# Position-term table from 64-row products on two halves of the array, in an attention and experts kernel

**Trace summary.** How to read it: one execution, slowest core, us unless ns; L and a number is a source line. 1 busy time by engine, 2 the same in 40 slices (tenths; PEclk the granted TensorE clock), 3 DMA queues, 4 the chain that set the end, 5 groups by cost and what they waited for, 6 DMA issues and landing times. The chain is left out here.

```text
span 2534.5 us, 30620 instructions
## 1 busy us (share of the span) xinstructions
PE 2260.8 (89%) x11056; PEld 1650.2 (65%) x11056; DVE 1292.5 (51%) x2239; ACT 993.2 (39%) x1591; POOL 1420.8 (56%) x1007
## 2 busy tenths in 40 slices
PE   4799888999888998899998299998899999999997
PEld 3455555555455554555554188887788888888886
DVE  5556666667656766566673544553223323333232
ACT  2254444544445454444454122222333343343341
POOL 3166555666455665565567321213586777777863
PEclk8699999999999999999998599999899999999999
DMA  6444433535244342435410511202344544544542
GB/s 218 95 114 111 97 100 90 160 83 140 69 111 125 105 124 76 115 102 152 109 47 7 173 51 38 76 26 57 131 130 132 144 114 132 154 118 131 136 108 25
DMA packets 252870, 267.77 MB, mean 106 GB/s; under 512 B 120880, under 2 KB 212784, under 8 KB 245424
## 3 DMA queue, kind: packets, MB, share of 16 engines
q1 hardware_dynamic: 227344, 173.65, 26.1%
q0 software_dynamic: 25376, 92.17, 12.9%
HBM read 169.43 MB, written 96.13 MB: 105 GB/s over the span
## 5 line engine op out<-in xcount | busy, mean ns | idle before, releaser
L654 ACT ACTIVATE PT<-bank 128x512 f32<-128x512 f32 x768 | 455.7, 597 | 665.2 <-PE bank L886 638.9
L757 DVE TENSOR_REDUCE nm<-bank 128x1 f32<-128x512 f32 x768 | 518.8, 686 | 331.7 <-PE bank L867 330.1
L586 POOL TENSOR_TENSOR psum_acc<-psum_acc,PT 128x512 f32<-128x512 f32 x480 | 606.2, 1288 | 112.8 <-ACT PT L654 108.3
L1427 DVE TENSOR_TENSOR bank<-bank,gated 128x512 f32<-128x512 f32 x156 | 109.2, 700 | 558.6 <-PE bank L1461 558.4
L867 PE MATMUL bank<-K,Q 128*128 128x512 f32 x768 | 330.6, 446 | 58.7 <-DMA Q<-q_rows 36.8
L1119 POOL TENSOR_TENSOR ws_lo<-raw,ws_hi 128x2304 fp32r<-128x2304 f32 x57 | 304.2, 5348 | 130.1 <-ACT ws_hi L1210 129.7
L1461 PE MATMUL bank<-hT_hi,ws_hi 128*128 128x512 f32 x936 | 367.2, 392 | 6.9 <-DVE placed L1348 6.0
L1461 PE MATMUL bank<-hT_hi,ws_lo 128*128 128x512 f32 x936 | 368.9, 394 | 0.0
L1461 PE MATMUL bank<-hT_lo,ws_hi 128*128 128x512 f32 x936 | 368.4, 394 | 0.0
L586 POOL TENSOR_TENSOR psum_acc<-PT 128x512 f32<-128x512 f32 x96 | 129.5, 1355 | 385.5 <-ACT PT L654 382.5
L885 PE MATMUL bank<-Q,K 128*128 128x512 f32 x768 | 321.2, 418 | 21.6 <-DMA Q<-nmT 19.9
(11 more groups left out here) (178 smaller groups left out, 3162.4 us busy)
## 6 DMA issues: line engine op xcount, KB each, us to landing
g_rows<-g_flat SPq DMA_DIRECT2D x192, 128.0 KB, 2.5
Q<-q_rows SPq DMA_DIRECT2D x72, 256.0 KB, 4.6
k_rows<-staging SPq DMA_DIRECT2D x24, 512.0 KB, 3.1
q_rows<-staging SPq DMA_DIRECT2D x24, 512.0 KB, 3.1
K<-k_rows SPq DMA_DIRECT2D x12, 1024.0 KB, 8.0
g_skewed<-g_rows SPq DMA_DIRECT2D x192, 64.0 KB, 2.6
out<-ring SPq DMA_DIRECT2D x9, 768.0 KB, 3.5
w_hi<-w_split SPq DMA_DIRECT2D x33, 192.0 KB, 3.3
```

The costliest lines, as they stand in the source:

```text
L586: nc.gpsimd.tensor_tensor(psum_acc[:, j, :], slot(s[1] - 1) if kt == 1 else psum_acc[:, j, :], slot(s[1]), ALU.add).then_inc(sum_done, 1)
L654: nc.scalar.activation(PT[:, n % PT_BUFS, :], st_ps[n % ST_BANKS][:, :], ACT.Exp).then_inc(exp_done, 1)
L757: nc.vector.tensor_reduce(nm[:, i % 2, i // 2:i // 2 + 1], mx_ps[i % 2][:, :], AX.X, ALU.max, negate=True).then_inc(mx_done, 1)
L1427: nc.vector.tensor_tensor(u_ps[K % 2][:, :], u_ps[K % 2][:, :], gated[:, K % 2, :], ALU.mult).then_inc(hid_done, 1)
```

**Starting point.**

| what | value |
|---|---|
| median of 3 runs | 2542.63 us (2539.47 to 2547.58) |
| the profiled execution | 2536.29 us |
| its span | 2534.5 us |
| TensorE busy | 2260.8 us, 89% of the span |
| VectorE busy | 1292.5 us, 51% |
| ScalarE busy | 993.2 us, 39% |
| GpSimd busy | 1420.8 us, 56% |
| products of the table G | 288, median 393 ns each, from 26.3 to 1279.5 us |
| copies of G by ScalarE | 96, median 592 ns each |

**Reference program.**

```python
q = heads(x @ Wq + bq)
k = heads(x @ Wk + bk)
v = heads(x @ Wv + bv)
attn = jnp.einsum('bqd,bkd->bqk', q, k) / np.sqrt(HD)
Rh = _get_rel_pos(h, h, rel_h)
Rw = _get_rel_pos(w, w, rel_w)
rq = q.reshape(b * NH, h, w, HD)
rel_bias_h = jnp.einsum('bhwc,hkc->bhwk', rq, Rh)
rel_bias_w = jnp.einsum('bhwc,wkc->bhwk', rq, Rw)
attn = (attn.reshape(b * NH, h, w, h, w) + rel_bias_h[:, :, :, :, None] + rel_bias_w[:, :, :, None, :]).reshape(b * NH, hw, hw)
attn = jax.nn.softmax(attn, axis=-1)
out = jnp.einsum('bqk,bkd->bqd', attn, v)
```

**Patch.** Each group of 128 queries now gets its 512 table columns from products over 64 rows: heads 0 and 1 (rows 0 to 63) give 256 columns in one bank, heads 2 and 3 (rows 64 to 127) give 256 columns in the other. Two groups of queries share the two banks (a "double"), so a unit has two doubles of 12 products of 256 columns in place of four groups of 3 products of 512. `rel_g` is block-diagonal over two heads only. Both banks of a double must be free before its first product. ScalarE still makes four copies of 128x512 for a unit, now to two stretches of `g_flat` each. The doubles stand at slots 11 and 13, in place of 10, 11, 13 and 14; the store of the table is issued one slot earlier and the load of the skewed table two slots later.

```diff
-G_AT = (10, 11, 13, 14)
+G_AT = (11, 13)
...
             for t in range(QT):
-                n = at + G_AT[t]
-                put(("G", v, t), pe=n)
-                put(("hi", "G", v, t), act=n + 1)
+                n = at + G_AT[t // 2]
+                put(("G", v, *divmod(t, 2)), pe=n)
+                put(("hi", "G", v, *divmod(t, 2)), act=n + 1)
             put(("gout", v), sp=n + 1)
-            put(("gin", v), sp=n + 5)
+            put(("gin", v), sp=n + 8)
...
-        rel_g = sb("rel_g", [P, 2, 2, HG, REL + 1], F32R)
+        rel_g = sb("rel_g", [P, 2, 2, 2, REL + 1], F32R)
...
-                        nc.scalar.activation(g_flat[:, t, :], ps[:, :], ACT.Copy).then_inc(misc_hi, 1)
+                        to = g_flat[:, 2 * double:2 * double + 2, :].rearrange("p t (a n) -> p t a n", a=2)[:, :, :, pair * P:pair * P + P]
+                        nc.scalar.activation(to, ps[:, :].rearrange("p (t a n) -> p t a n", t=2, a=2), ACT.Copy).then_inc(misc_hi, 1)
...
-                            own = lambda a, j: rel_g[j * D:j * D + D, a, :, j, 0:REL]
+                            own = lambda a, j: rel_g[j * D:j * D + D, a, :, j % 2, 0:REL]
...
                 elif s[0] == "G":
-                    u, t = s[1:]
+                    u, double, pair = s[1:]
                     h = u % HALVES
-                    if t == 0:
-                        pe.wait_ge(misc_free, freed(("q", u)))
-                        if u == 0:
-                            pe.wait_ge(rel_ready, 1 + 2 * HG)
-                    cols = slice(t * P, t * P + P)
-                    split_mm(ps[:, :], [(staging[:, 0, h, cols], staging[:, 1, h, cols], wide(rel_g[:, 0]), wide(rel_g[:, 1]))]
-                             ).then_inc(misc_full, 1)
+                    if pair == 0:
+                        if double == 0:
+                            pe.wait_ge(misc_free, freed(("q", u)))
+                            if u == 0:
+                                pe.wait_ge(rel_ready, 1 + 2 * HG)
+                        continue
+                    both = (misc_ps[(MISC[s] - 1) % MISC_BANKS], ps)
+                    for t2 in range(2):
+                        t = 2 * double + t2
+                        cols, to = slice(t * P, t * P + P), slice(t2 * 2 * P, (t2 + 1) * 2 * P)
+                        for n, (a, c) in enumerate(((0, 0), (0, 1), (1, 0))):
+                            for heads in range(2):
+                                rows = slice(heads * 2 * D, (heads + 1) * 2 * D)
+                                last = mm(both[heads][:, to], staging[rows, a, h, cols], wide(rel_g[rows, c]), start=n == 0, stop=n == 2)
+                                if t2 == 1 and n == 2:
+                                    last.then_inc(misc_full, 1)
```

More of the change, by code:

```diff
@@ L95, in timetable @@
     for t in range(QT):
-        put(("G", 0, t), pe=z + 10 + t)
-        put(("hi", "G", 0, t), act=z + 11 + t)
+        put(("G", 0, *divmod(t, 2)), pe=z + 10 + t // 2 * 2)
+        put(("hi", "G", 0, *divmod(t, 2)), act=z + 11 + t // 2 * 2)
         both(("T", 0, 4 + t), z + 11 + t, 1, 2)
@@ L122, in timetable @@
     for t in range(QT):
-        put(("G", 1, t), pe=z + 31 + 2 * t)
-        put(("hi", "G", 1, t), act=z + 32 + 2 * t)
+        put(("G", 1, *divmod(t, 2)), pe=z + 31 + t // 2 * 4)
+        put(("hi", "G", 1, *divmod(t, 2)), act=z + 32 + t // 2 * 4)
     put(("gout", 1), sp=z + 39)
@@ L490, in run @@
                         u = s[1]
-                        sp.wait_ge(misc_hi, HI["hi", "G", u, QT - 1] + 1)
+                        sp.wait_ge(misc_hi, HI["hi", "G", u, 1, 1] + 1)
                         if u >= 2:
@@ L627, in _ @@
                     elif item[0] == "G":
-                        u, t = item[1:]
-                        if t == 0 and u:
+                        u, double, pair = item[1:]
+                        if (double, pair) == (0, 0) and u:
                             act.wait_ge(g_out, u * 8 * 16)
-                        if t == 0 and u >= 3:
+                        if (double, pair) == (0, 0) and u >= 3:
                             act.wait_ge(o_done, u - 2)
-                        nc.scalar.activation(g_flat[:, t, :], ps[:, :], ACT.Copy).then_inc(misc_hi, 1)
+                        to = g_flat[:, 2 * double:2 * double + 2, :].rearrange("p t (a n) -> p t a n", a=2)[:, :, :, pair * P:pair * P + P]
+                        nc.scalar.activation(to, ps[:, :].rearrange("p (t a n) -> p t a n", t=2, a=2), ACT.Copy).then_inc(misc_hi, 1)
                     elif item[0] == "bt":
```

**Effect.** New time over old: 1.0138, so slower.

The changed kernel takes 2579.21 us (2577.07 to 2583.09, 4 runs) beside 2544.52 us for the kernel before: a ratio of 1.0138, 95% interval 1.0114 to 1.0161. Timed again later, beside the kernel before on the same chip, it took 2578.65 us against 2538.35 us, a ratio of 1.0155 (1.0136 to 1.0174). The changed kernel is slower by 1.4 to 1.6%.

What follows compares the result with a forecast made beforehand. TensorE was taken to set the pace in attention: 7 us saved in odd units less 4 us lost in three even units, net 3 to 4 us less, predicting 2538 us, range 2520 to 2560 us.

Steps and rivals of the forecast that it cites:

- the net is some 3 to 4 us less: Whole kernel: 7 us saved in odd units, 4 us lost in three even units, start-up counted as nothing.
- The cost of the new products: TensorE, per unit: table products 1.7 us in place of 2.75, shape changes 0.4 us, saving about 0.65 us.
- the saving would reach the end in the 11 odd units: Attention, odd units: about 0.65 us saved in each shortens the kernel, 7 us in all.
- the even units would come out even: Attention, even units: two TensorE waits grow with less work ahead of them and take the saving.
- the two waits: Even units: first double for the key projection's evacuation (already 0.46 us), next key projection for a G copy (already 0.27 us).
- the three units with a transpose at slot 12: Three even units: transpose waits for a double's copy, second double for that transpose; 1.5 us each, 4 us in all.
- The way to the other side: Array halves do not overlap: shape changes add 0.4 us a unit, even units over 1 us; 2562 us; slower by over 0.3%: 0.28.

**Why the prediction was wrong.**

The prediction was 2538 us, 3 to 4 us less than before, with a range of 2520 to 2560 us. Measured were 2579.2 us, 35 us more than the 2544.5 us of before. (Its sums are rounded loosely: three times 1.5 us is 4.5 and not 4, and 2542.6 us less 3 to 4 us is 2539. Neither bears on the miss.) A slot, below, is one tile of scores of one head with its exponential, and a unit is 32 slots.

**What it left out is the main cause.** The sum counted the products and the waits between them; the step that failed is the one that ended it there ("the net is some 3 to 4 us less"), with no term for the load that brings the table of position terms back from memory, skewed, which the diff moved from slot 19 to slot 21. At slot 20 in eight units stands the load of the next group's K, 1.5 MB, in the same issue queue. The table's eight loads now stood behind it: they started later, as K's load itself first waited 2.69 us for K's rows to land in memory in the unit looked at, and took 10.06 us to issue there in place of 4.86. TensorE waited 2.65 to 5.96 us at the end of each of the eight units, and its granted clock was 0.50 (1.2 GHz) from 501 to 504 us, around the end of the wait of 3.28 us in the unit looked at. With K's load moved behind the table's and nothing else altered, the changed kernel took 2550.56 us beside 2578.65 us on the same chip. With the load alone moved to slot 21 in the kernel before, that kernel took 2565.09 us, 1.0124 times its time. Both ways the load's place is worth 28 to 30 us, most of the loss. "DMA: Bandwidth & Descriptors" of the Trainium skill says, in "Queues, rings and completion order", that each engine takes its descriptors in the order of the ring; the trace agrees, with 2.7 us in the median from the issue of one of the table's loads to its landing when they stand ahead of K's loads and 7.6 us when they stand behind them. The issuing itself took 5.12 us ahead of K's loads and 10.06 us behind them.

**The cost of the new products came out near.** The products of a unit's table were to take 1.7 us in place of 2.75, plus 0.4 us for changes of the array's shape, a saving of 0.65 us. Measured: 2 x 0.89 = 1.78 us, plus 2 x 0.22 us, a saving of about 0.5 us. "TensorEngine Tiling (Array Packing)" of the Trainium skill names in "Theoretical Speedup" up to 2x for at most 64 rows, and in "Key Properties" a drain at each change of tiling. The two halves of the array did overlap here (twelve products took 1.26 us with those of one half first, 0.89 us alternating), but for 1.4x, and the 0.22 us around each double is what agrees with the drain.

**That the saving would reach the end in the 11 odd units, 7 us in all, was wrong.** It is taken back within the unit. The value projection at slot 15 waits for ScalarE's copy of the second batch of table products (slot 13): it starts 0.64 us behind the product before it, in place of 0.23, and the next one 0.34 us behind it. From the first slot of one odd unit to its transposed maxima, TensorE took 47.56 us after (738.17 to 785.73) and 46.62 us before (715.72 to 762.34); 0.80 us of the 0.94 had come already ahead of the table's products, and over the rest the two kernels are nearly even (0.15 us).

**That the even units would come out even was wrong in size.** The prediction had the two waits right, but not what they cost. They grew from 0.46 to 1.23 us and from 0.27 to 0.95 us, and with the table's load put back to slot 19 each of seven even units, from the evacuation of the transposed maxima ahead of it to that of its own, is 0.74 to 0.79 us longer than before, 5.4 us in all. The second wait is for a copy that stands behind slot 14's exponential, and so behind slot 14's scores. From those scores to the projection it took 1.81 us before, with a group of 0.7 us of table products in between, which so cost nothing. The change moved that work ahead of slot 14's scores, where it costs its time, and the scores-to-projection stretch stayed (1.91 us). Placement alone is enough for it: old products of 128 rows, two groups in each of slots 11 and 13, took 1.0076 times the time of before with 1.79 us in that stretch, and the changed kernel with its load put back took 1.0059. For the three units with a transpose at slot 12 4 us were counted; the stretches that hold them are together 2.2 us longer (2.34, -1.13 and 1.01 us), and 0.6 us with the load put back.

**The way to the other side** that the prediction gave, halves that do not overlap and 2562 us, did not come about. With the products of one half all ahead of those of the other, and the table's load at slot 19, the kernel took 2569.26 us, 1.0140 times the kernel before beside it.

**What stays open:** of the 15.4 us by which attention ends later with the load put back, 5.4 us lie in the seven even units and about 1.8 us in the start-up. Nearly all of the other 8 us lie in the eleven stretches that hold the end of an even unit and the odd unit behind it (-0.8 to 2.6 us each), where the waits are much as before. In the one boundary that was followed slot by slot a wait of 2.0 to 2.1 us for the transposed maxima stands in both kernels, and with the load put back the slots behind it run slower for a while, 1.7 us in all; the granted clock over the whole stretch is 0.97 there and 1.00 before. Why the clock falls there and not before was not tested.

**What to carry to other kernels.**

A change to one engine's work often comes with a small move in another queue; price the move by what now stands ahead of it in that queue, above all a large transfer between a load and its reader. A load of small pieces that someone waits for goes ahead of a large one that nobody needs yet: the order alone was worth 28 us here. And work that stands inside a wait is free: before it is moved, look at what ends that wait. Here 0.7 us of products had filled the time until a copy was made; moved ahead of the scores that this copy stands behind, they cost TensorE's time, and the wait stayed.

**What the runs showed of the hardware that was not expected.**

Products on the two halves of the array overlapped only in part. Twelve of 256 columns, each with its own weights, took 0.89 us alternating between the halves and 1.26 us with one half first: 0.074 and 0.105 us each. What keeps the first from half of the second was not tested, nor whether the two banks that they write to have a part in it.

Behind 1.5 MB in one queue the issuing itself was slower: eight issues that took 4.86 us took 10.06 us, and the store of the maxima behind them in the same queue went out 17 us later than before (499.22 against 482.35 us), in a kernel that at this point was 13 us behind.

The clock's fall depends on more than the one wait before it. At the same boundary of two units, before, a wait of 2.10 us was followed by products at full speed (granted clock 1.00 from 487.6 to 492.4 us); in the changed kernel with the table's load put back, a wait of 2.02 us was followed by a granted clock of 0.52 from 497 to 500 us, and eight products on 32-column tiles took nearly twice as long. The rows, first before, then with the load put back:

```profile
487.65 0.50 PE L885 MATMUL bank<-Q,K 128*128 128x512 f32 x1 [2.10 <-DMA Q<-nmT]
...
489.69 1.07 PE L898 MATMUL bank<-PT,V 128*32 128x512 f32 x8
```

```profile
495.33 0.50 PE L895 MATMUL bank<-Q,K 128*128 128x512 f32 x1 [2.02 <-DMA Q<-nmT]
...
498.11 1.94 PE L908 MATMUL bank<-PT,V 128*32 128x512 f32 x8
```
